# Graph layer with top-p attention: tile 0 of step 1 masked during the projection rounds, a separate slot for each tile's product with S, the last norm tile by tile on ScalarE and GpSimd

## The diff under test

Tile 0 of step 1 has its flag read in projection round 11 (`FLAG_ROUND`) and is masked after round 12. The flags of the other tiles of step 1 go to bank trp[0] instead of ms. The product with S is still added tile by tile, now in an order in which the mask of a tile comes before the add of the product of the tile ahead of it. The last norm is done for single tiles: sums and squares with ScalarE, mean and scale with GpSimd, then gamma, beta and x with GpSimd. gamma, beta and x (`x_again`) are loaded before the last five tiles of the stored S. Buffers of `y1` and `xt` are cut in parts and moved. `between_brackets` has one operation less.

```diff
-LN_ROWS = ((0, 8), (8, 16), (0, 8), (8, 12), (12, 16))
+LN_ROWS = ((0, 8), (8, 16))
+OUT_ROWS = ((0, 4), (4, 8), (8, 12), (12, 15), (15, 16))
+FLAG_ROUND = 11
...
-            seq.step(eng.tensor_tensor(col(15), col(14), col(12), ALU.mult))
-            return eng.tensor_tensor(t, col(15), lo[:, k, 0:1], ALU.add)
+            return eng.tensor_scalar(t, col(14), col(12), lo[:, k, 0:1], ALU.mult, ALU.add)
...  SyncE
-            for u in range(NT):
+            for u in range(NT - 5):
                 load_st(u)
             sp.wait_ge(lg_full, 2 * NT)
             sp.dma_start(gb[:, 0, :], gamma.partition_broadcast(P)).then_inc(gb_loaded, 16)
             sp.dma_start(gb[:, 1, :], beta.partition_broadcast(P)).then_inc(gb_loaded, 16)
-            sp.wait_ge(pt_full, 4 * (NT + 13))
             sp.dma_start(x_again[:, :, :], x.rearrange("(t p) d -> p t d", p=P)).then_inc(x_again_loaded, 16)
-            final_blocks = LN_ROWS[2:]
-            for n, (first, last) in enumerate(final_blocks):
-                sp.wait_ge(y_final, n + 1)
+            for u in range(NT - 5, NT):
+                load_st(u)
+            for first, last in OUT_ROWS:
+                sp.wait_ge(y_final, last)
...  GpSimd
+            def set_mean(a):
+                pool.wait_ge(y_summed, a + 1)
+                pool.tensor_scalar(mean[:, a:a + 1], y_sum[:, a:a + 1], -1.0 / D, None, ALU.mult).then_inc(mean_set, 1)
+
+            def set_scale(a):
+                col = slice(a, a + 1)
+                pool.wait_ge(y_squared, a + 1)
+                seq.settle()
+                seq.step(pool.tensor_scalar(sq_sum[:, col], sq_sum[:, col], 1.0 / D, LN_EPS, ALU.mult, ALU.add))
+                seq.step(pool.tensor_tensor(rstd[:, col], sq_sum[:, col], power[:, 0:1], ALU.pow))
+                pool.tensor_tensor(sq_sum[:, col], mean[:, col], rstd[:, col], ALU.mult).then_inc(scale_set, 1)
+
+            def finish(a):
+                y = hy[:, a, :]
+                pool.wait_ge(y_normed, a + 1)
+                pool.wait_ge(gb_loaded, 32)
+                pool.wait_ge(x_again_loaded, 16)
+                seq.step(pool.tensor_tensor(y, y, gb[:, 0, :], ALU.mult))
+                seq.step(pool.tensor_tensor(y, y, gb[:, 1, :], ALU.add))
+                pool.tensor_tensor(y, y, x_again[:, a, :], ALU.add).then_inc(y_final, 1)
...
+            for n in range(5, NT + 7):
...
+                if live(n - 7):
+                    set_mean(n - 7)
...
+                if live(n - 7):
+                    set_scale(n - 7)
+                if n >= NT + 3:
+                    for a in range(4 * (n - NT - 3), 4 * (n - NT - 3) + 4):
+                        finish(a)
...  TensorE
+                    if t == FLAG_ROUND:
+                        turn_flags(1, 0)
                     v_products(t)
...
-                wait(pe, z_read if s else xa_done, a)
-                if s and a == 0:
-                    pe.wait_ge(v_done, NT)
-                nc.tensor.matmul(ms[0:1, D:D + P], flag[:, a % NK:a % NK + 1], ident[:, :],
+                if s and a:
+                    row = trp[0][0:1, 0:P]
+                    pe.wait_ge(y_lo_set, NT)
+                    pe.wait_ge(pt_copied, 4 * (ga - 1) - 1 if a > 1 else 4 * NT)
+                else:
+                    row = ms[0:1, D:D + P]
...
+                nc.tensor.matmul(row, flag[:, a % NK:a % NK + 1], ident[:, :],
...
-            v_rounds(0, 2)
-            logits(1, 1)
-            v_rounds(2, 4)
+            v_rounds(0, 1)
             logits(1, 2)
-            v_rounds(4, 7)
+            v_rounds(1, 5)
             logits(1, 3)
-            v_rounds(7, 10)
+            v_rounds(5, 8)
             logits(1, 4)
-            v_rounds(10, NT)
+            v_rounds(8, 14)
             logits(1, 5)
+            v_rounds(14, NT)
+            turn_flags(1, 1)
...  ScalarE
+            for n in range(5, NT + 9):
                 a = n - 4
+                if live(n - 2):
+                    evaluate(2, n - 2)
+                if live(n - 1):
+                    evaluate(1, n - 1)
+                if live(n - 7):
+                    sum_squares(n - 7)
+                if live(a):
+                    copy_pt(NT + a, 0)
+                    copy_pt(NT + a, 1)
+                if live(n - 9):
+                    normalize(n - 9)
+                if n > 5 and live(n):
+                    exponentials(1, n)
+                if live(a):
+                    copy_pt(NT + a, 2)
+                    copy_pt(NT + a, 3)
+                if live(n):
+                    evaluate(0, n)
+                if live(n - 6):
+                    sum_rows(n - 6)
...  VectorE
+            v_rounds(9, FLAG_ROUND)
+            read_flags(1, 0)
+            v_rounds(FLAG_ROUND, 13)
+            mask(1, 0)
+            v_rounds(13, 14)
             search(1, 1)
+            v_rounds(14, 15)
+            row_maximum(1, 5)
             v_rounds(15, 16)
+            read_flags(1, 1)
             search(1, 2)
-            for n in range(4, NT + 4):
-                if live(n - 5):
-                    add_z(n - 5)
-                read_flags(1, n - 4)
-                if n > 4 and live(n):
-                    row_maximum(1, n)
-                mask(1, n - 4)
-                if n > 4 and live(n - 2):
+            read_acc(1, 0)
+            mask(1, 1)
+            for n in range(5, NT + 5):
+                if n > 5:
+                    if live(n - 4):
+                        read_flags(1, n - 4)
+                    if live(n):
+                        row_maximum(1, n)
+                    if live(n - 4):
+                        mask(1, n - 4)
+                add_z(n - 5)
+                if live(n - 2):
                     search(1, n - 2)
-                read_acc(1, n - 4)
-                if n == NT + 2:
-                    dve.wait_ge(acc_read, NT + 8)
-                    dve.wait_ge(z_read, 8)
-                    center(2, hy)
...
+                if live(n - 4):
+                    read_acc(1, n - 4)
```

More of the change, by code:

```diff
@@ L129, in gnn_kernel @@
         colacc = at("colacc", [P, N], F32, o + 10 * 4096)
-        y1 = at("y1", [P, NT, D], F32, o + 12 * 4096)
+        y1_parts = [at("y1_a", [P, 8, D], F32, o + 8 * 4096), at("y1_b", [P, 4, D], F32, o + 13 * 4096),
+                    at("y1_c", [P, 2, D], F32, o + 14 * 4096), at("y1_d", [P, 2, D], F32, o + 15 * 4096)]
+        xt_parts = [at("xt_a", [P, 4, D], F32, o + 12 * 4096), at("xt_b", [P, 8, D], F32, o + 10 * 4096),
+                    at("xt_c", [P, 2, D], F32, o + 14 * 4096 + 2048), at("xt_d", [P, 2, D], F32, o + 15 * 4096 + 2048)]
         hy, _ = sb("hy", [P, NT, D])
@@ L144, in gnn_kernel @@
         k_hi, o = sb("k_hi", [P, N], F32R)
-        squares_late = at("squares_late", [P, NT // 2, D], F32, o)
+        gb = at("gb", [P, 2, D], F32, o)
         k_lo, o = sb("k_lo", [P, N], F32R)
-        gb = at("gb", [P, 2, D], F32, o)
+        x_again = at("x_again", [P, NT, D], F32, o)
         q_both, _ = sb("q_both", [P, N], F32R)
         e, o = sb("e", [P, NK, N])
-        xt = at("xt", [P, NT, D], F32, o + 3 * 8192)
-        x_again = at("x_again", [P, NT, D], F32, o + 8192)
         squares = [at(f"squares{i}", [P, NT // 2, D], F32, o + 8192 * (i + 1)) for i in range(2)]
@@ L161, in gnn_kernel @@
         w12, o = sb("w12", [P, 2, P])
+        y_junk = at("y_junk", [P, 2, D], F8, o)
         w33, _ = sb("w33", [P, 2, P])
@@ L195, in gnn_kernel @@
         expo, _ = sb("expo", [P, STEPS])
-        rowsum, _ = sb("rowsum", [P, NT])
+        rowsum, o = sb("rowsum", [P, NT])
+        y_sum = at("y_sum", [P, NT], F32, o)
+        sq_sum, _ = sb("sq_sum", [P, NT])
         d_f, _ = sb("d_f", [P, NT])
@@ L216, in gnn_kernel @@
         x_again_loaded, stored = sem("x_again_loaded"), sem("stored")
+        y_summed, mean_set, y_squared, scale_set, y_normed = (sem("y_summed"), sem("mean_set"), sem("y_squared"),
+                                                              sem("scale_set"), sem("y_normed"))
         s_loaded = [sem("s_loaded0"), sem("s_loaded1")]
@@ L251, in live, with y1_tile, xt_tiles @@
             return 0 <= t < NT
+        def y1_tile(t):
+            part, first = (0, 0) if t < 8 else (1, 8) if t < 12 else (2, 12) if t < 14 else (3, 14)
+            return y1_parts[part][:, t - first, :]
+        def xt_tiles(first, last):
+            part, start = (0, 0) if first < 4 else (1, 4) if first < 12 else (2, 12) if first < 14 else (3, 14)
+            return xt_parts[part][:, first - start:last - start, :]
         def evals_before(s, i, u):
@@ L475, in scale_y @@
                     pool.wait_ge(y_turned, t - 1)
-                y = y1[:, t, :]
+                y = y1_tile(t)
                 pool.tensor_scalar(y_scaled[:, t % 2, 0:D], y, d_f[:, t:t + 1], None, ALU.mult).then_inc(scaled_y, 1)
@@ L499, in _ @@
             first_guess(1, 0)
-            scale_ys(0, 3)
+            scale_ys(0, 1)
+            grow(1, 1)
+            scale_ys(1, 3)
```

(148 more changed lines are left out.)

30 lines of the change are left out of this document (5 added, 25 removed).

## What the kernel has to compute

```python
h = jnp.maximum(_layernorm(x), 0.0)
S = adj + jnp.eye(n)
Rf = S / jnp.clip(S.sum(axis=1, keepdims=True), 1e-12)
Rb = S / jnp.clip(S.sum(axis=0), 1e-12)[:, None]
Xf, Xb, Xa, Z = h, h, h, 0
for s in range(2):
    logits = (Xa @ W1) @ W2 @ (Xa @ W3).T
    A = softmax over the entries of a row kept by top-p (P_NUC = 0.9)
    Xf, Xb, Xa = Rf @ Xf, Rb @ Xb, A @ Xa
    Z = Z + (Xf @ U1[s] + Xb @ U2[s] + Xa @ U3[s])
Y = h + Z
out = x + (Y - mean(Y)) / jnp.sqrt(var(Y) + 1e-5) * gamma + beta
```

## Where the time went without the edit

| what | value |
|---|---|
| time, median of 3 (lowest to highest) | 1010.76 us (1010.36 to 1012.33) |
| the profiled execution | 1009.34 us, span 1007.4 us |
| busy over the span: PE, DVE, ACT, POOL | 832.9, 773.8, 533.0, 527.3 us |
| busy from 570 to 690 us: PE, DVE, ACT, POOL | 105.25, 97.49, 75.51, 82.02 us |
| busy from 980 us to the end: PE, DVE | 0.00, 20.99 us |
| VectorE's wait for the product of tile 0 before it adds to hy, until 576.75 us | 10.83 us |
| last logits product of step 1 | starts at 847.8 us |
| x_again, 2048 KB, issue to landing | 16.5 us |
| a tile of the stored S, 2048 KB, issue to landing | 7.8 (st_even), 8.1 us (st_odd) |
| GpSimd addition of two tiles 128x128 (L390), min/median/max | 447/1556/2552 ns |
| GpSimd product of a tile 128x256 with a column (L477), median | 944 ns |

### Profiler output for the unedited kernel

One profiled execution on the slowest core, in us unless ns is written; L12 is line 12 of the kernel. 1 busy time (PEld: TensorE's weight loads), 2 busy tenths in 40 slices (PEclk: granted clock), 3 DMA queues, 4 the chain that ended last, 5 costly groups with the idle time before them and its releaser, 6 DMA issues.

```text
span 1007.4 us, 14065 instructions
## 1 busy us (share of the span) xinstructions
PE 832.9 (83%) x4326; PEld 696.9 (69%) x4326; DVE 773.8 (77%) x1978; ACT 533.0 (53%) x668; POOL 527.3 (52%) x1427
## 2 busy tenths in 40 slices
PE   0887999999999989899795689889799986779980
PEld 0776887787778778689684567767577765657760
DVE  6668898999899977044748589888899869768677
ACT  3365666666666653257674365646565754622110
POOL 3025455645664551157877087866668782834010
PEclk9987999999999999889997799989899998989995
DMA  5048676667666660000004222222111312222302
GB/s 175 1 146 272 190 217 210 220 199 214 212 213 204 173 188 1 1 1 1 1 2 167 84 83 85 84 85 84 49 49 72 102 67 84 84 86 82 96 1 84
DMA packets 25274, 110.04 MB, mean 109 GB/s; under 512 B 2912, under 2 KB 10848, under 8 KB 19040
## 3 DMA queue, kind: packets, MB, share of 16 engines
q1 hardware_dynamic: 22880, 92.23, 25.3%
q0 software_dynamic: 2304, 16.78, 8.6%
HBM read 73.35 MB, written 35.65 MB: 108 GB/s over the span
## 4 chain that ended last, share of the span: by engine, by line
PE 41%; DVE 24%; issue 15%; POOL 10%; ACT 5%; DVEq 1%; POOLq 0%; ACTq 0%
PE ms L752 11%; DVE cand L1211 5%; PE acc L706 4%; DVE win L1200 4%; PE trp L739 3%; DVE top L1225 2%; DVE cand L1230 2%; POOL hi L284 2%; PE lg L672 2%; PE acc L707 2%; PE trp L697 2%; PE lg L673 2%; PE lg L602 2%; ACT junk L944 1%; DVE e L1316 1%
## 5 line engine op out<-in xcount | busy, mean ns | idle before, releaser
L964 ACT COPY pt<-trp 128x512 f32<-128x512 f32 x128 | 72.3, 589 | 283.5 <-PE trp L739 164.1
L944 ACT ACTIVATE junk<-e,tr 128x2048 fp8e4<-128x2048 f32 x64 | 128.3, 2004 | 18.0 <-POOL tr L293 16.3
L952 ACT ACTIVATE junk<-e,tr 128x2048 fp8e4<-128x2048 f32 x64 | 128.5, 2008 | 2.9
L752 PE MATMUL ms<-xa,pt 128*128 128x256 f32 x512 | 125.5, 395 | 4.8 <-ACT pt L964 4.8
L752 PE MATMUL ms<-hy,pt 128*128 128x256 f32 x512 | 115.9, 379 | 0.8 <-ACT pt L964 0.8
L752 PEld LDWEIGHTS ms<-xa,pt 128*128 128x128 f32 x512 | 97.6, 198 | 20.7 <-issue 8.5
L1211 DVE MAX8 cand<-win 128x8 f32<-128x128 f32 x512 | 105.3, 280 | 2.2
L752 PEld LDWEIGHTS ms<-hy,pt 128*128 128x128 f32 x512 | 94.8, 190 | 13.4 <-issue 1.2
L1200 DVE SCALAR_TENSOR_TENSOR win<-e,tr 128x1024 f32<-128x1024 f32 x64 | 82.5, 1289 | 19.7 <-POOL tr L293 18.1
L739 PE MATMUL trp<-ident,e 128*128 128x128 f32 x512 | 72.0, 280 | 29.0 <-DVE p_inv L1338 29.0
L706 PE MATMUL acc<-h_split,st_hi 128*128 128x512 f32 x256 | 95.3, 411 | 0.0
(11 more groups left out here) (190 smaller groups left out, 2120.9 us busy)
## 6 DMA issues: line engine op xcount, KB each, us to landing
s_rows<-in_adj_dram SPq DMA_DIRECT2D x16, 1024.0 KB, 8.4
st_store<-st_hi SPq DMA_DIRECT2D x32, 512.0 KB, 3.1
st_store<-st_lo SPq DMA_DIRECT2D x32, 512.0 KB, 4.0
colacc<-in_adj_dram POOLq DMA_DIRECT2D x16, 1024.0 KB, 11.0
st_even<-st_store SPq DMA_DIRECT2D x8, 2048.0 KB, 7.8
st_odd<-st_store SPq DMA_DIRECT2D x8, 2048.0 KB, 8.1
x_in<-in_x_dram SPq DMA_DIRECT2D x2, 1024.0 KB, 7.1
x_again<-in_x_dram SPq DMA_DIRECT2D x1, 2048.0 KB, 16.5
```

Of the source, the lines that this page charges most:

```text
L752: last = nc.tensor.matmul(ms[:, 0:D], pt[:, j % 2, b, :], rhs[:, i, :], start=(i == 0), stop=(i == NT - 1))
L944: nc.scalar.activation(junk[:, :], e[:, k, :], ACT.Relu, bias=tr[:, k, 0:1], scale=-1.0, accum_out=gs[:, k, 0:1], saturate=False).then_inc ...
L952: nc.scalar.activation(junk[:, :], e[:, k, :], ACT.Sign, bias=tr[:, k, 0:1], scale=-1.0, accum_out=gs[:, k, 1:2], saturate=False).then_inc ...
```

## Measured

Slower: a run takes 2.5% more time than it did.

The kernel after takes 1036.95 us (median, 1035.66 to 1039.2); the kernel before, beside it, 1011.55 us. Ratio 1.0253, 95% interval 1.0233 to 1.0273: slower by 2.5%. The profiled execution has a span of 1035.1 us.

The account below looks back on a forecast made before the run. The prediction took the second half as bound by a ring of TensorE, VectorE, ScalarE and GpSimd, one turn per row tile. Sum: 1010.8 - 10 (start) - 15 (loop) - 15 (end) + 10 (loads) = 981 us, range 966 to 999.

Parts of the forecast that it names:

- The end: After the last product: 4 us of sums and scale, then GpSimd's operations for four tiles, 9 us; minus 15.
- The loop: Turns of the row tiles: TensorE no longer waits for the add into hy, part moves to VectorE; minus 15 us.
- The start: First tiles: tile 0 masked inside the projection rounds, waits go, the mask holds up rounds; net minus 10 us.
- the 18 us of waits that were to go: At the start: TensorE's up to 7.5 us for a mask and VectorE's 10.8 us for tile 0's product.
- The loads: Tile 11's load waits for the last logits, then queues behind x_again; TensorE loses 13 us, the ring about 10.
- The strongest way to slower: At the end: GpSimd's 48 operations at 2.5 us each, 120 us from near 917, ending near 1040; slower 0.10.

## Review

### Why the prediction was wrong

The prediction was 981 us, faster; the kernel took 1036.95 us, slower by 2.5%. **The main cause: several pieces of work were put into engines' in-order queues behind something that comes late. Four of these places together cost 35 us: with them moved, and all else of the change kept, the kernel took 1002.3 us (0.9917 of the kernel before).** The two largest are GpSimd's 48 last operations behind the sums of tile 12 (14 us) and the load of tile 11 behind the last logits and x_again (11 us). The other two are the squares ahead of the copies in the loop, and two evaluations behind the copies at the start.

Below, the mask of a tile is timed by the reciprocal that ends it.

- **The end, forecast as -15, cost 3 us more.** The price was right: a two-input GpSimd operation on 128x256 took 0.72 us where 0.75 was taken. The count was wrong. The sum assumed four tiles left when the last product is done. In the trace GpSimd idled for 16.4 us until 978.85, began the last operations of tile 0 only at 980.86, and had twelve tiles left when the last product was added at 1001.91. The time from the last mask to the end grew from 41.0 to 44.3 us. With these operations begun one turn earlier, eight tiles in that turn, it was 30.8 us and the kernel took 1023.1 us. The block for tiles 0 to 3 stands in GpSimd's program behind a wait for tile 12's sum, and ScalarE makes that sum after its copies for tile 14; reading the two orders side by side would have shown it.
- **The loop, forecast as -15, missed by most: it lost 12 us** between the masks of tiles 3 and 9, and up to tile 15 some 9 us beside what the loads cost. The wait that was to go (the flag for the add into hy, 22.7 us between 585 and 850 us) did go. TensorE's waits there still add up to 38.0 us (39.3 before): the tile-by-tile norm put one short operation, the squares, between ScalarE's evaluations and its copies; it waits for GpSimd, and TensorE waited 22.9 us in seven turns for the copies. The clock fell too: behind one such wait of 3.74 us the granted clock was 0.50 for 5 us, and eight matmuls took 3.75 instead of 1.97 us. Between those two masks TensorE was busy for 149.9 us (646 matmuls) at a mean clock of 0.89, before for 140.9 us (638) at 0.95. With the squares behind the copies that wait was 9.1 us, TensorE busy for 142.7 us (639) at 0.94 and the last mask 7.0 us sooner; over all runs the squares' place is worth 4 to 7 us between the two masks. The kernel still took 1040.4 us, because GpSimd's final work then began 13.5 us later. The prediction took the removal of a wait for the removal of time, and gave the work added on ScalarE and GpSimd no price. About 5 us of this loss are not explained by an edit of the change; the kernel before with the early mask alone takes 4.1 us longer in the same stretch, with 4.9 us more of busy time for the same 638 matmuls, at a clock of 0.92.
- **The start, forecast as -10, cost 6 us.** The early mask alone, put into the kernel before, gave 1004.1 us (7 us less), so the idea holds, though not all of the 18 us of waits that were to go: VectorE's 10.83 us for tile 0's product were still 8.27. In the change it came with other orders: the projection rounds ended 18.7 us later (8.5 us with the early mask alone). The first load of the stored S is issued behind them, TensorE waited 8.18 us for it, and tile 0, masked 40 us sooner, was transposed 7.0 us later than before. And ScalarE stood idle for 22.1 us in front of tile 0's copies while the search of tile 3 needed an evaluation behind them. The net was +6 at the mask of tile 3. Moving two evaluations ahead of those copies gave back 5 us. The other 10 us of the rounds (searches and row maxima placed earlier in them) and the late load were not tried alone.
- **The loads, forecast as +10, were right:** TensorE waited 12.98 us where 13 was forecast, and with the loads in a row the kernel took 1025.9 us, 11 us less. A part of the exact match is luck: the last logits and the need for the tile both came 16 to 17 us later than assumed (the loads behind the logits at 864.78, the need at 868.95 us), and x_again took 11.3 us where 10 was taken and the kernel before had shown 16.5.
- **The strongest way to slower** named the right engine and nearly the right end (1040), by a wrong road: operations at 2.5 us each. They ran at 0.72 to 0.74 us, and one or two in a run were stretched. The number came near by luck.

Even with the four places moved, the kernel is 21 us above the 981, though the load order, forecast at +10, is one of the four. Against the kernel before, its mask of tile 3 is 1 us later (-10 forecast), the way from there to the mask of tile 15 is 2 us longer (-15 forecast), and the end is 10 us shorter (-15 forecast). So the queue orders explain why the change was slower than before; that the loop gains nothing even without them remains the prediction's own miss.

### What to carry to other kernels

When work is moved to an engine "with room", price its place in that engine's program, not only its duration: write down for each moved operation what stands ahead of it and when that is released. GpSimd's busy share of 57% here said nothing about whether a queue is free at the needed time. And an edit judged by the end time alone can hide a gain: the squares behind the copies gave 7 us in the loop and lost 11 at the end, which only an event followed turn by turn shows. A wait of TensorE can also cost more than its length, as here, where the matmuls behind it ran at the lower clock: compare its busy time for the same matmuls, and not only its waits.

### What was not expected of the hardware

GpSimd's two-input operation takes 0.72 to 0.74 us, but one in the run took 2.67 us. Timeline of GpSimd, 960 us on, and of VectorE, 986 to 992 us, kernel after:

```profile
987.85 0.74 POOL L531 TENSOR_TENSOR hy<-hy,gb 128x256 f32<-128x256 f32 x1
988.66 2.67 POOL L532 TENSOR_TENSOR hy<-hy,gb 128x256 f32<-128x256 f32 x1
991.40 0.74 POOL L533 TENSOR_TENSOR hy<-hy,x_again 128x256 f32<-128x256 f32 x1
```

```profile
985.75 2.27 DVE L1367 MATCH_REPLACE8 e<-ties,e 128x2048 f32<-128x2048 f32 x1
988.06 2.67 DVE L1388 SCALAR_TENSOR_TENSOR e<-e,t_star 128x2048 f32<-128x2048 f32 x1
```

It ends at 991.33, 0.60 us after the end of VectorE's two-input pass over SBUF (990.73), which itself took 2.67 instead of 2.35 us; VectorE's MATCH_REPLACE8 just ahead, with one large input, stretched nothing. The Trainium skill, "SBUF — State Buffer", section "SBUF: two separate sides", calls it an exclusive lock that a VectorE operation with two SBUF inputs also takes against a GpSimd operation that reads SBUF; the trace agrees, 2.67 against 0.74 us. The lock explains single operations, not the outcome.

For the usual price the Trainium skill, "GPSIMD Engine Reference", section "3.1 Elementwise — side-by-side cycle accounting", has 4497 ns for 2048 elements; scaled to 256 elements that is an estimate of 0.56 us. The trace has 0.72 us, 0.16 us more; no run here tells what the difference is.
